# All q products of layer 1 ahead of its attention, and the transposes of the maxima one step later

## The chip, the cores and the metric

The kernel runs on the 8 cores of one Trainium2 chip. The time of a run is that of its slowest core, in microseconds (us) of device time. A core has TensorE (PE in the profile; PEld are its weight loads), VectorE (DVE), ScalarE (ACT), GpSimd (POOL) and SyncE (SP), which work side by side and wait for each other by semaphores. All cores run the same program: two cores share one batch, and each computes layers 0 to 2 for all 512 tokens of its batch and layer 3 for its own 256.

## The reference

Four cross-attention layers in a row, batch 4, width 512, float32:

```
x = layer0(x, ctx)      # layernorm, 16 heads of 32, 512 keys of ctx; + MLP 512 -> 2048 -> 512 (gelu)
x = layer1(x, ctx)      # 32 query heads of 16 in 8 groups, 8 key heads, additive mask; layernorm after
x = layer2(x, ctx)      # 16 heads of 32, keys and values from layernorm(ctx); + tanh(gate) * out
x = layer3(ctx, x)      # queries from x, 1024 keys: x and ctx; rmsnorm, MLP
# attention of each layer
q, k, v = x @ Wq + bq, ctx @ Wk + bk, ctx @ Wv + bv
out = softmax(q k^T * scale + mask) v @ Wo + bo + x
```

## The kernel before

**Products.** Every product of float32 operands is made of three matmuls of halves (high*high, high*low, low*high; lines 1005 to 1007), since the matmuls run on rounded operands: `ACT` rounds to the high half, `DVE` or `POOL` subtracts for the low half. A product has four chunks of the 512 rows, three matmuls each, and each chunk can be a step of its own, `("part", step, c)`: a piece, as it is called below.

**Attention.** A unit of layer 1 is one of 8 key heads with its 4 query heads; layers 0, 2 and 3 have four units of four heads. Before a unit's scores the maximum of each query's scores is taken: TensorE makes the scores with the queries on the partitions, VectorE reduces them to a column of `mcol`. This happens in two ways. Early maxima (`emax`, lines 1098 and 1520) are made two tiles at a time, a pair, in the `score_banks`, before the attention starts. Late ones (`max`, lines 1116 and 1539) are made in a ring of two banks between the attention's own steps. In layer 1 VectorE also adds the mask, and takes one half of a pair after the other (line 1529). When a unit's last maximum is there, `maxT` (lines 1125 and 1556) transposes `mcol` on TensorE, VectorE makes the rows `nm_hi` and `nm_lo` of it, and SP copies them by two DMAs into the stack of the queries (line 874), where the scores find them as further rows of the product. TensorE's first score of a unit waits for these two DMAs (`mrow_in`).

The attention itself goes by groups, one for each unit and 128 keys: two steps of scores (`score`, line 1154), the exponentials on ScalarE (`pt`, line 1358), and `pv` (line 1184 in layer 1). A step of scores in layer 1 gets its mask either by ScalarE, which places it into the banks ahead (line 1264), or, for two of eight, by four matmuls (lines 1166 and 1167).

**Order.** `layer_steps` (line 142) writes one list of steps; every engine walks it and takes the steps that are its own, so the order of the list is the order of each engine. `WOVEN` (line 117) names the products ahead of an attention, in order; `EARLY` says how many pairs of maxima are made there; `in_parts` (line 104) puts one pair behind each piece once `FIRST` pieces are through. In layer 1 only the first unit's pairs went through `in_parts`, starting with the 16th piece; two further pairs and one v product followed. `FILL` (line 126) says how many steps (late maxima, `maxT`, and what `Q1_AT` and `K3_AT` insert) each group of the attention takes between its scores and its `pv`. The q products of layer 1's units 4 and 5 (q2) and 6 and 7 (q3) were such steps. `with_splits` (line 285) then places the loads of weights (issued by ScalarE, line 737) and their splits (line 1320 on ScalarE, line 741 on POOL or VectorE) by rules: a load goes where the slot's former weights have had their last use, the splits some time behind it.

**Parts.** A q or k product is taken from its bank by ScalarE into a pair of part buffers (`part_full`, `part_high`), POOL makes the low half, and SP copies both by DMA into the stack. `PARTS_OF` (line 341) gives the buffers of each product, `STACKS_AT` (line 361) moves the DMAs of a product to another step of SP's walk.

Of the kernel before, what the change touches and what calls it, by code (L numbers as in the profile page):

```python
# [28 lines left out]
F32 = mybir.dt.float32  # L29
# [10 lines left out]
NC = D // P  # L40
# [6 lines left out]
PTB = 4  # L47
# [56 lines left out]
def in_parts(main, between, first):  # L104
    out, pieces, gap = [], iter(between), 0
    for step in main:
        for c in range(NC):
            out.append(("part", step, c) if c < NC - 1 else step)
            gap += 1
            if gap > first:  # L110
                out += next(pieces, [])
    return out + [s for piece in pieces for s in piece]
# [2 lines left out]


WOVEN = ("q0 q1 v0 q2 v1 q3 v2 v3",
         "q0 q1 v3 v1",
         "q0 k1 q2 q1 k2 k3 q3",
         "k0b q0 v4 k1 q1 k1b k2b q2 k2 v5 v6 q3 v7")  # L120
FIRST = (15, 15, 12, 20)
EARLY = (16, 10, 16, 16)

Q1_AT = (30, 65)
K3_AT = (3, 5)
FILL = ((3, 3, 4, 3, 4, 4, 2, 3, 4, 4, 0, 0, 0, 0, 0, 0),
# [3 lines left out]

# [11 lines left out]
def layer_steps(L):  # L142
    n = L.n
    if n == 1:
        pairs = [(u, j, t, 0) for u in range(L.units) for j in range(2) for t in range(NT)]
    else:
        pairs = [(u, j, t, h) for u in range(L.units) for j in range(4) for t in range(0, L.qt, 2) for h in range(L.halves)]


    def closes(u, j, t, h):  # L150
        return [("maxT", n, u)] if (u, j, t, h) == [p for p in pairs if p[0] == u][-1] else []

    def early(count):
        return [[("emax", n, *p)] + closes(*p) for p in pairs[:count]]

    def late(count):
        out = []
        for u, j, t, h in pairs[count:]:
            second = ("max", n, u, j + 2, t, h) if n == 1 else ("max", n, u, j, t + 1, h)
            out += [("max", n, u, j, t, h), second] + closes(u, j, t, h)  # L160
        return out

    def q(u):
        return ("q", n, u)

    def k(u, h=0):
        return ("k", n, u, h)

    def v(t, layer=n):
        return ("v", layer, t)  # L170

    woven = []
    for name in WOVEN[n].split():
        at = int(name[1])
        woven.append(q(at) if name[0] == "q" else k(at, len(name) - 2) if name[0] == "k" else v(at, 3 if n == 1 else n))
    if n == 0:
        done = EARLY[n]
        steps = []
        for c in range(NC):
            steps.append(("ctx", c))  # L180
            steps += [("part", k(u), c) if c < NC - 1 else k(u) for u in range(2)]
        steps += [k(2), ("stats", 0, "x"), ("norm", 0, "x"), k(3)] + [("xT", 0, "z", c) for c in range(NC)] + [("keys",)]
        steps += in_parts(woven, early(done), FIRST[n])
    elif n == 1:
        done = EARLY[n]
        steps = turns_between([("xT", 1, "x", c) for c in range(NC)], [v(0, 3)])
        first_unit = len([p for p in pairs if p[0] == 0])
        steps += in_parts(woven, early(done)[:first_unit], FIRST[n])
        steps += [s for piece in early(done)[first_unit:] for s in piece]
        steps += [("part", v(2, 3), c) for c in range(NC - 1)] + [v(2, 3)]  # L190
    elif n == 2:
        done = EARLY[n]
        steps = [("aT", 0), ("aT", 1)]
        for c in range(NC):
            steps += [("part", s, c) if c < NC - 1 else s for s in (k(0), v(0))] + ([("aT", c + 2)] if c + 2 < NC else [])
            steps += [("norm", 1, "out")] if c == 1 else []
        steps += [v(1), v(2)] + turns_between([("xT", 2, "z", c) for c in range(NC)], [v(3)])
        pieces = early(done)
        for t in range(NT):
            pieces[2 * t + 2].append(("scaled", 2, t))  # L200
        steps += in_parts(woven, pieces, FIRST[n])
    else:
        done = EARLY[n]
        steps = turns_between([("xT", 3, "x", c) for c in range(NC)], [k(0)])
        steps += in_parts(woven, early(done), FIRST[n])

    groups = [(u, kt) for u in range(L.units) for kt in range(L.kt)]
    fill = late(done)
    for place, step in {1: [(Q1_AT[0], q(2)), (Q1_AT[1], q(3))], 3: [(K3_AT[0], k(3)), (K3_AT[1], k(3, 1))]}.get(n, []):
        fill.insert(place, step)  # L210
    counts = FILL[n]
    assert sum(counts) == len(fill)
    per = 4 // L.heads
    steps += [("biased", n, "o")] if n < 2 else []
    steps += [("score", n, 0, i) for i in range(per)]
    for g, (u, kt) in enumerate(groups):
        part = fill[sum(counts[:g]):sum(counts[:g + 1])]
        ahead = [("score", n, *divmod(per * (g + 1) + i, L.slots)) for i in range(per)] if g + 1 < len(groups) else []
        steps += part[0:1] + ahead[0:1] + part[1:2] + ahead[1:2] + (part[2:] if n in (1, 3) else part[2:3])
        steps += ([("pv_half", n, u, kt)] if n != 1 else []) + [("pv", n, u, kt)]  # L220
        if kt == L.kt - 1:
            steps.append(("heads", n, u))
        if kt == 1 and u and n != 1:
            steps.append(("at", n, u - 1))
        elif kt == 1 and u and n == 1 and u % 2 == 0:
            steps.append(("at", n, u - 1))
        steps += [] if n in (1, 3) else part[3:]
    steps.append(("at", n, L.units - 1))

    outs = [("o", n, t) for t in range(L.qt)]  # L230
    steps += [("part", o, c) for o in outs[:2] for c in range(NC - 1)] + outs

    if n in (0, 3):
        steps += [("norm", n, "mid")]
        if n == 0:
            steps += [("k", 1, 0, 0)] + [v(t, 1) for t in range(NT)]
        steps += [("xT", n, "mid", c) for c in range(NC)] + [("biased", n, "down")]
        if n == 0:
            steps.append(("ctx_in",))
        for i, name in enumerate(MLP_ORDER):  # L240
            f = int(name[-1])
            steps += [("up", n, f, m) for m in range(NC)] if name[:2] == "up" else [("down", n, f)]
            if n == 0 and name == "up1":
                steps.append(("norm", 2, "ctx"))
            if n == 0 and name == "down1":
                steps.append(("mask_split",))
            if n == 0 and name == "down2":
                steps.append(("mask_in",))
        steps.append(("mlp_out", n))
    return steps  # L250
# [87 lines left out]

PARTS_OF = ((0, 1, 2, 3, 4, 5), (0, 1), (0, 1, 4), (0, 1, 2, 3, 4, 5))

def parts_used():
    used = {}
    for L in LAYERS:
# [12 lines left out]

STACKS_AT = {("k", 0, 1, 0): (), ("k", 0, 2, 0): (), ("k", 0, 3, 0): (),
             ("q", 0, 0): (("q", 0, 0), ("k", 0, 1, 0)), ("q", 0, 1): (("q", 0, 1), ("k", 0, 2, 0)),
             ("q", 0, 2): (("q", 0, 2), ("k", 0, 3, 0))}

# [6 lines left out]
def build(nc, A, out):  # L371
    ctx = ExitStack()
# [4 lines left out]
    def sem(name):  # L377
        s = ctx.enter_context(nc.semaphore(name))
        sems.append(s)
        return s  # L380

    with ctx:
# [3 lines left out]
        def place(name, shape, dt=F32):  # L386
            at = -(-nc.sbuf_base // 32) * 32
            return at, sb(name, shape, dt)

        def over(name, shape, at, dt=F32R):  # L390
            return nc.alloc_sbuf_tensor_at(name, shape, dt, offset=at)
# [7 lines left out]
        at_at, at = place("at", [P, NC, S])  # L399
        v_base, v = place("v", [P, 8, D])  # L400
# [11 lines left out]
        parts = [(sb(f"part_full{i}", [P, S]), sb(f"part_high{i}", [P, S])) for i in range(2)]  # L412
# [21 lines left out]
        at_high = over("at_high", [P, NC, S], wide_at + NC * S * 4)  # L434
        at_low = over("at_low", [P, NC, S], at_at)
        k_late = [over("k_late0", [P, 4, S], ctx_at + NC * S * 4), over("k_late1", [P, 4, S], ctx_at)]
        hid_high = over("hid_high", [P, 2, NC, S], pt_at)
        hid_low = over("hid_low", [P, 2, NC, S], wide_at)
        mask_raw = over("mask_raw", [P, NC, S], qs_at, F32)
# [64 lines left out]
        norm_done = sem("norm_done")  # L504
        var_done, rstd_done = sem("var_done"), sem("rstd_done")
        hi_done, lo_done = sem("hi_done"), sem("lo_done")
        split_stacked = [sem(f"split_stacked{i}") for i in range(2 + PTB)]
        krows_in, rows1_in = sem("krows_in"), sem("rows1_in")
        krow3_in = [sem(f"krow3_in{i}") for i in range(UB)]
        values1_out, joined = sem("values1_out"), sem("joined")  # L510
# [15 lines left out]
        N_BIASED, biased = {}, 0  # L526
# [1169 lines left out]
```

## Time and profile before

| | |
|---|---|
| median of 3 runs | 774.68 us (772.53 to 797.24) |
| the profiled execution | 780.77 us |
| its span on the slowest core (core 6) | 778.6 us; all cores 766.7 to 778.6 |
| busy: PE, DVE, ACT, POOL | 682.1 (88%), 434.4 (56%), 376.2 (48%), 160.9 us (21%) |
| granted TensorE clock, mean of the cores | 0.935 to 0.950 |
| bytes moved | 69.35 MB in 38479 packets |

All rows below are of core 6. A start is in us from the span's start; `x8` is a number of merged instructions, and `[1.32 <-DVE mcol L1533]` says that the engine sat idle for 1.32 us ahead of the row, and that what ended this was VectorE's line 1533. A granted clock of 1.00 is 2.4 GHz; the lower level is 1.2 GHz, so 0.58 is a mixture of both.

### The profile page before, as it was taken

How to read it: one execution, taken by the hardware profiler on the slowest of the kernel's cores; microseconds unless marked ns; L12 is line 12 of the kernel's file. 1: busy time of each engine (PE TensorE's matmuls, PEld its weight loads, DVE VectorE, ACT ScalarE, POOL GpSimd, SP SyncE). 2: the span in 40 equal slices, each digit the busy share in tenths (PEclk: the TensorE clock that was granted, in tenths of full speed). 3: DMA queues.
4: the chain of work that ended last, by engine and by line, in shares of the span. 5: the costliest groups of instructions: out<-in, count | busy, mean ns of one | idle time of the engine just before them, and what ended most of it. 6: DMA issues, size and time to landing. Idle time of an engine off the chain costs nothing.

```text
span 778.6 us, 10158 instructions; the slowest of 8 cores (766.7 to 778.6 us)
## 1 busy us (share of the span) xinstructions
PE 682.1 (88%) x3648; PEld 433.6 (56%) x3648; DVE 434.4 (56%) x820; ACT 376.2 (48%) x507; POOL 160.9 (21%) x140
## 2 busy tenths in 40 slices
PE   6778999899999878888788889879998889897798
PEld 4555334778888643333333466634357666554787
DVE  4757662568541376676664364936424833753663
ACT  5503664052431436777977424256625125752541
POOL 2303421112003700010321012736102111310100
PEclk9889999899999969999977999989999999999799
DMA  8396000483333610011100133770006636100440
GB/s 264 69 222 188 31 2 1 121 231 109 108 109 110 174 50 7 2 56 57 53 2 2 33 88 87 164 218 2 2 2 160 153 106 200 27 3 0 172 152 28
DMA packets 38479, 69.35 MB, mean 89 GB/s; under 512 B 3358, under 2 KB 6111, under 8 KB 38432
## 3 DMA queue, kind: packets, MB, share of 16 engines
q1 hardware_dynamic: 23120, 38.83, 19.9%
q10 hardware_dynamic: 15312, 29.89, 11.8%
q8 instruction: 31, 0.51, 0.3%
q14 instruction: 16, 0.13, 0.1%
HBM read 40.75 MB, written 0.52 MB: 53 GB/s over the span
## 4 chain that ended last, share of the span: by engine, by line
PE 59%; DVE 18%; DMA 9%; ACT 6%; issue 5%; POOL 1%; SPq 1%; ACTq 0%; DVEq 0%; POOLq 0%
PE bank L1005 8%; PE bank L1007 7%; PE bank L1006 7%; PE score_banks L1154 6%; PE bank L1123 5%; PE bank L1205 5%; DVE mcol L1533 5%; PE bank L1207 4%; PE bank L1184 3%; ACT pt L1358 3%; PE score_banks L1246 3%; PE score_banks L1248 3%; PE score_banks L1247 3%; DVE bank L1547 2%; DMA w<-in_down 2%
## 5 line engine op out<-in xcount | busy, mean ns | idle before, releaser
L1358 ACT ACTIVATE pt<-score_banks 128x1024 f32<-128x1024 f32 x160 | 159.6, 1019 | 96.0 <-PE score_banks L1154 80.7
L1547 DVE CUSTOM_DVE_ANT_0 bank<-bank,wide 128x512 f32<-128x512 f32 x108 | 73.4, 708 | 32.1 <-PE bank L1123 31.6
L1550 DVE TENSOR_REDUCE mcol<-bank 128x1 f32<-128x512 f32 x96 | 64.6, 686 | 47.5 <-PE bank L1123 46.8
L1320 ACT ACTIVATE w_high<-w 128x512 fp32r<-128x512 f32 (+1 forms) x116 | 67.1, 615 | 37.8 <-DMA w<-in_o 11.3
L1005 PE MATMUL bank<-x_high,w_high 128*128 128x512 f32 (+1 forms) x208 | 77.4, 372 | 3.8 <-ACT denT L1380 1.1
L1006 PE MATMUL bank<-x_high,w_low 128*128 128x512 f32 (+1 forms) x208 | 75.0, 361 | 0.0
L1007 PE MATMUL bank<-x_low,w_high 128*128 128x512 f32 (+1 forms) x208 | 74.8, 360 | 0.0
L741 POOL TENSOR_TENSOR w_low<-w,w_high 128x512 fp32r<-128x512 f32 (+1 forms) x44 | 53.6, 1234 | 80.1 <-ACT w_high L1320 79.8
L1533 DVE TENSOR_REDUCE mcol<-score_banks 128x2 f32<-128x1024 f32 x48 | 56.5, 1223 | 23.9 <-PE score_banks L1113 23.9
L932 POOL TENSOR_TENSOR part_full<-part_full,part_high 128x512 fp32r<-128x512 f32 (+1 forms) x21 | 26.5, 1263 | 175.8 <-ACT part_high L1340 175.8
L741 DVE TENSOR_TENSOR w_low<-w,w_high 128x512 fp32r<-128x512 f32 x72 | 53.1, 766 | 16.3 <-ACT w_high L1320 16.1
L1264 ACT ACTIVATE score_banks<-mask_raw 128x1024 f32<-128x1024 f32 x48 | 49.3, 1028 | 18.7 <-DVE mcol L1529 17.2
L1123 PE MATMUL bank<-ks 64*128 64x512 f32 x108 | 47.1, 493 | 12.3 <-DVE mcol L1547 10.6
L1205 PE MATMUL bank<-pt,v 128*32 128x512 f32 (+1 forms) x512 | 55.4, 504 | 1.4 <-ACT pt L1358 0.7
L1154 PE MATMUL score_banks<-qs,ks 99*128 99x512 f32 (+1 forms) x192 | 51.2, 373 | 5.8 <-ACT pt L1358 4.4
L1578 DVE STREAM_TRANSPOSE denT<-bank 128x512 f32<-128x512 f32 (+1 forms) x20 | 13.3, 663 | 74.9 <-PE bank L1207 50.2
L1207 PE MATMUL bank<-pt,ones 128*32 128x512 f32 (+1 forms) x512 | 53.9, 493 | 0.0
L1005 PEld LDWEIGHTS bank<-x_high,w_high 128*128 128x128 f32 x208 | 41.6, 200 | 14.3 <-issue 2.8
L1123 PEld LDWEIGHTS bank<-ks 64*128 64x128 f32 x108 | 19.4, 198 | 52.6 <-issue 52.2
L1154 PE MATMUL score_banks<-ks 64*128 64x512 f32 x128 | 40.1, 508 | 9.1 <-ACT score_banks L1264 5.0
L1006 PEld LDWEIGHTS bank<-x_high,w_low 128*128 128x128 f32 x208 | 41.7, 201 | 5.1
L1007 PEld LDWEIGHTS bank<-x_low,w_high 128*128 128x128 f32 x208 | 41.5, 199 | 5.4
(171 smaller groups left out, 1252.3 us busy)
## 6 DMA issues: line engine op xcount, KB each, us to landing
w<-in_up ACTq DMA_DIRECT2D x7, 1024.0 KB, 6.2
ks<-part_high SPq DMA_DIRECT2D x24, 256.0 KB, 4.3
w<-in_down ACTq DMA_DIRECT2D x6, 1024.0 KB, 5.3
ks<-pt SPq DMA_DIRECT2D x18, 256.0 KB, 4.0
w<-in_o ACTq DMA_DIRECT2D x4, 1024.0 KB, 8.9
qs<-part_high SPq DMA_DIRECT2D x14, 256.0 KB, 4.3
ks<-part_full SPq DMA_DIRECT2D x12, 256.0 KB, 4.5
w<-in_q ACTq DMA_DIRECT2D x3, 1024.0 KB, 6.9
```

Of the source, the lines that this page charges most:

```text
L741: return engine.tensor_tensor(low, whole, high.bitcast(F32), ALU.subtract)
L1005: nc.tensor.matmul(o, high, m_high, start=(c == 0), stop=False)
L1006: nc.tensor.matmul(o, low, m_high, start=False, stop=False)
L1007: last = nc.tensor.matmul(o, high, m_low, start=False, stop=(c == NC - 1))
L1123: nc.tensor.matmul(o[:, :], q_head(g, j)[rows, t * P:(t + 1) * P], k_of(g, h, kh)[rows, :], start=True, stop=True).then_inc(ring_full[Fals ...
L1154: last = nc.tensor.matmul(o, k_of(g, kt // NT, kh)[rows, kt % NT * P:(kt % NT + 1) * P], q_head(g, j)[rows, 0:L.queries], start=n != 1 or ...
L1205: nc.tensor.matmul(num[rows, 0:L.queries], v_at(n, kt)[:, f0:f0 + 32], p_, start=kt == 0, stop=kt == L.kt - 1)
L1207: last = nc.tensor.matmul(den[rows, 0:L.queries], ones[:, :], p_, start=kt == 0, stop=kt == L.kt - 1)
L1320: nc.scalar.activation(high_of[SLOT[i]][:, c, 0:width(i)], weight_slot(i)[:, c, :], ACT.Copy).then_inc(w_high_done, 1)
L1358: nc.scalar.activation(pt[:, i % PTB], score_banks[:, 2 * (i % 2):2 * (i % 2) + 2, :], ACT.Exp, scale=L.scale).then_inc(exp_done, 1)
L1533: nc.vector.tensor_reduce(mcol[:, g % 2, h, L.qt * j + t:L.qt * j + t + 2], early_bank(e), AX.X, ALU.max).then_inc(emax_done, 1)
L1547: nc.vector.tensor_tensor_reduce(bank[:, :], bank[:, :], wide[:, 0, t, :], 1.0, LOWEST, ALU.add, ALU.max, col).then_inc(free_of(step), 1)
```

## The change

1. **Layer 1's q2 and q3** are made ahead of the attention, behind q1 and one v product. The pairs of maxima, now 12 in place of 10, stand one behind each piece from the 13th piece on, all through `in_parts`. `Q1_AT` is gone.
2. **Two more part buffers**, chunks 2 and 3 of `at` (the attention's output, written only from unit 4 on) with their halves in `at_high`, hold q2 and q3. SP stacks q2 at the end of unit 1 and q3 at the end of unit 3.
3. **`maxT` of early units** stands one pair later, and that of the last early unit is the first fill step of the attention (layers 0, 2 and 3 too).
4. **`FILL` of layer 1** has 111 steps in place of 117, four a group but for three groups; the first group of the other layers has one more.
5. **The bias additions ahead of `down`** (POOL) stand behind `up1`, and in layer 0 behind the layernorm of ctx.
6. By the placement rules the load of weight 16 (layer 2's k) and its splits, and the splits of 17 (layer 2's v), move from units 3 to 5 of layer 1 to its first groups, as the slot of q's weights comes free sooner.

```diff
 WOVEN = ("q0 q1 v0 q2 v1 q3 v2 v3",
-         "q0 q1 v3 v1",
+         "q0 q1 v3 q2 q3 v1 v2",
-FIRST = (15, 15, 12, 20)
-EARLY = (16, 10, 16, 16)
+FIRST = (15, 12, 12, 20)
+EARLY = (16, 12, 16, 16)
-Q1_AT = (30, 65)
 FILL = (...
-        (6, 5, 4, 5, 4, 5, 4, 5, 4, 4, 4, 5, 4, 5, 4, 5, 4, 4, 4, 5, 4, 4, 4, 5, 4, 4, 2, 0, 0, 0, 0, 0),
+        (4, 4, 4, 4, 4, 4, 4, 4, 4, 4, 4, 4, 4, 4, 4, 4, 4, 4, 5, 4, 4, 4, 5, 4, 4, 4, 5, 0, 0, 0, 0, 0),
...
     def early(count):
-        return [[("emax", n, *p)] + closes(*p) for p in pairs[:count]]
+        out, closing = [], []
+        for p in pairs[:count]:
+            out.append([("emax", n, *p)] + closing)
+            closing = closes(*p)
+        return out
 
     def late(count):
-        out = []
+        out = closes(*pairs[count - 1])
...
-        first_unit = len([p for p in pairs if p[0] == 0])
-        steps += in_parts(woven, early(done)[:first_unit], FIRST[n])
-        steps += [s for piece in early(done)[first_unit:] for s in piece]
-        steps += [("part", v(2, 3), c) for c in range(NC - 1)] + [v(2, 3)]
+        steps += in_parts(woven, early(done), FIRST[n])
...
-    for place, step in {1: [(Q1_AT[0], q(2)), (Q1_AT[1], q(3))], 3: [(K3_AT[0], k(3)), (K3_AT[1], k(3, 1))]}.get(n, []):
+    for place, step in {3: [(K3_AT[0] + 1, k(3)), (K3_AT[1] + 1, k(3, 1))]}.get(n, []):
...
-        steps += [("xT", n, "mid", c) for c in range(NC)] + [("biased", n, "down")]
+        steps += [("xT", n, "mid", c) for c in range(NC)]
...
-            if n == 0 and name == "up1":
-                steps.append(("norm", 2, "ctx"))
+            if name == "up1":
+                steps += ([("norm", 2, "ctx")] if n == 0 else []) + [("biased", n, "down")]
...
-PARTS_OF = ((0, 1, 2, 3, 4, 5), (0, 1), (0, 1, 4), (0, 1, 2, 3, 4, 5))
+PARTS_OF = ((0, 1, 2, 3, 4, 5), (0, 1, 0, 6, 7), (0, 1, 4), (0, 1, 2, 3, 4, 5))
...
-             ("q", 0, 2): (("q", 0, 2), ("k", 0, 3, 0))}
+             ("q", 0, 2): (("q", 0, 2), ("k", 0, 3, 0)),
+             ("q", 1, 2): (), ("heads", 1, 1): (("q", 1, 2),), ("q", 1, 3): (), ("heads", 1, 3): (("q", 1, 3),)}
...
+        parts += [(at[:, c, :], at_high[:, c, :].bitcast(F32)) for c in (2, 3)]
```

TensorE ahead of layer 1's attention, before: the end of one v product, the pairs of maxima in `score_banks`, the transpose (line 1134), and the start of the next v product.

```order
L1005 MATMUL bank<-w_high,ctx_high 128x512
L1006 MATMUL bank<-w_high,ctx_low 128x512
L1007 MATMUL bank<-w_low,ctx_high 128x512
L1113 MATMUL score_banks<-ks 128x512 x16
L1134 MATMUL bank<-ident,mcol 16x128
L1113 MATMUL score_banks<-ks 128x512 x4
```

The same place now (the lines are two further on): pieces of q3 (`x_high`) and of a v product, each followed by one pair.

```order
L1007 MATMUL bank<-x_high,w_high 128x512
L1008 MATMUL bank<-x_high,w_low 128x512
L1009 MATMUL bank<-x_low,w_high 128x512
L1115 MATMUL score_banks<-ks 128x512 x2
L1007 MATMUL bank<-w_high,ctx_high 128x512
L1008 MATMUL bank<-w_high,ctx_low 128x512
L1009 MATMUL bank<-w_low,ctx_high 128x512
L1115 MATMUL score_banks<-ks 128x512 x2
L1136 MATMUL bank<-ident,mcol 16x128
```

Before, 20 matmuls of maxima stood together with the transpose among them; now there is a piece ahead of every pair, and a piece and a pair stand between a unit's last maximum and its transpose.

TensorE in layer 1's attention around the transpose of unit 5, before: a late maximum (line 1123), scores (1154), the transpose, the last scores of the group, two maxima and `pv` (1184).

```order
L1123 MATMUL bank<-ks 128x512
L1154 MATMUL score_banks<-ks 128x512 x2
L1134 MATMUL bank<-ident,mcol 16x128
L1154 MATMUL score_banks<-ks 128x512 x2
L1123 MATMUL bank<-ks 128x512 x2
L1184 MATMUL bank<-pt,vone 32x512 x4
L1123 MATMUL bank<-ks 128x512
L1154 MATMUL score_banks<-ks 128x512 x2
```

Now:

```order
L1156 MATMUL score_banks<-ks 128x512 x2
L1125 MATMUL bank<-ks 128x512 x2
L1136 MATMUL bank<-ident,mcol 16x128
L1186 MATMUL bank<-pt,vone 32x512 x4
L1125 MATMUL bank<-ks 128x512
L1156 MATMUL score_banks<-ks 128x512 x2
```

The last row of each is the first score that needs the rows of this transpose. Between the two stood a step of scores, three maxima and `pv`; now there are `pv` and one maximum.

ScalarE at the start of layer 1's attention, before: two masks are placed, then exponentials (line 1358), the load of weight 17, and further masks.

```order
L1264 ACTIVATE score_banks<-mask_raw 128x1024 [waits emax_done]
L1264 ACTIVATE score_banks<-mask_raw 128x1024
L1358 ACTIVATE pt<-score_banks 128x1024 [waits pv_done,score_full]
L737 DMA w<-in_v 128x4x512 [waits ring_full]
L1358 ACTIVATE pt<-score_banks 128x1024 [waits pv_done,score_full]
L1264 ACTIVATE score_banks<-mask_raw 128x1024 [waits exp_done]
```

Now (`w_in1` is the landing of the load two rows above the second exponential):

```order
L1360 ACTIVATE pt<-score_banks 128x1024 [waits pv_done,score_full]
L739 DMA w<-in_k 128x4x512 [waits ring_full]
L739 DMA w<-in_v 128x4x512 [waits ring_full]
L1360 ACTIVATE pt<-score_banks 128x1024 [waits pv_done,score_full]
L1266 ACTIVATE score_banks<-mask_raw 128x1024 [waits exp_done]
L1322 ACTIVATE w_high<-w 128x512 [waits w_in1]
L1360 ACTIVATE pt<-score_banks 128x1024 [waits pv_done,score_full]
```

The load of weight 16 (`in_k`) and its first split now stand ahead of the third exponential.

## Rows read from the trace of the kernel before

**Rows 1.** Stretches: length, busy us of PE, PEld, DVE, ACT, POOL; clock, DMA share.

```profile
269.40:287.10 17.70, 11.79 (x35) 6.40 (x34) 14.35 (x43) 1.97 (x2) 4.84 (x4) 0.58 0.07 27
287.10:440.00 152.90, 127.65 (x588) 51.59 (x587) 92.48 (x251) 119.95 (x129) 20.38 (x16) 0.90 0.10 29
```

**Rows 2.** Timeline, maxima ahead of layer 1: start, duration, engine, line, operation.

```profile
270.07 0.69 DVE L1529 CUSTOM_DVE_ANT_0 score_banks<-score_banks,wide 128x512 f32<-128x512 f32 x1
...
280.41 0.14 DVE L1529 DVE_READ_ACCUMULATOR2_ANT mcol<- 128x1 f32 x1
...
281.75 0.70 DVE L1529 CUSTOM_DVE_ANT_0 score_banks<-score_banks,wide 128x512 f32<-128x512 f32 x1
```

**Rows 3.** Timeline: the last v product, the first mask and the first score.

```profile
282.07 0.79 PE L1005 MATMUL bank<-w_high,ctx_high 128*128 128x512 f32 x1
...
284.49 1.03 ACT L1264 ACTIVATE score_banks<-mask_raw 128x1024 f32<-128x1024 f32 x1 [17.22 <-DVE mcol L1529]
...
287.10 0.73 PE L1154 MATMUL score_banks<-ks 64*128 64x512 f32 x4
```

**Rows 4.** Timeline, TensorE: q0 and q1 start, twelve matmuls apart.

```profile
258.17 0.40 PE L1005 MATMUL bank<-x_high,w_high 128*128 128x512 f32 x1
...
260.90 0.39 PE L1005 MATMUL bank<-x_high,w_high 128*128 128x512 f32 x1
```

**Rows 5.** Timeline, maxima ahead of layer 2: eight pairs, the transpose, the next pairs.

```profile
485.28 9.39 DVE L1533 TENSOR_REDUCE mcol<-score_banks 128x2 f32<-128x1024 f32 x8 [8.57 <-PE score_banks L1113]
...
494.72 0.28 PE L1134 MATMUL bank<-ident,mcol 128*16 128x128 f32 x1 [1.32 <-DVE mcol L1533]
...
496.20 9.39 DVE L1533 TENSOR_REDUCE mcol<-score_banks 128x2 f32<-128x1024 f32 x8 [0.57 <-PE score_banks L1113]
```

**Rows 6.** Waits of TensorE's transposes in the span: total us, times, longest.

```profile
PE bank L1134 <- DVE mcol L1533: 5.3, 4, 1.3
PE bank L1134 <- DVE mcol L1537: 4.7, 2, 2.3
```

**Rows 7.** Timeline, TensorE: pv of groups (3,0), (3,1), (3,2), (4,0), (4,1), (4,2) in layer 1.

```profile
352.13 1.06 PE L1184 MATMUL bank<-pt,vone 128*32 128x512 f32 x8
...
356.99 1.06 PE L1184 MATMUL bank<-pt,vone 128*32 128x512 f32 x8
...
362.95 1.06 PE L1184 MATMUL bank<-pt,vone 128*32 128x512 f32 x8
...
372.55 1.06 PE L1184 MATMUL bank<-pt,vone 128*32 128x512 f32 x8
...
376.04 1.06 PE L1184 MATMUL bank<-pt,vone 128*32 128x512 f32 x8
...
379.86 1.06 PE L1184 MATMUL bank<-pt,vone 128*32 128x512 f32 x8
```

**Rows 8.** Timeline, TensorE: a transpose and its score; the last unit's score.

```profile
341.11 0.27 PE L1134 MATMUL bank<-ident,mcol 128*16 128x128 f32 x1 [0.67 <-DVE mcol L1547]
...
344.48 0.50 PE L1154 MATMUL score_banks<-ks 64*128 64x512 f32 x2 [0.43 <-DMA ks<-nm_lo]
...
423.36 0.80 PE L1154 MATMUL score_banks<-ks 64*128 64x512 f32 x2 [1.55 <-DMA ks<-nm_lo]
```

**Rows 9.** Waits of TensorE from 287 to 440 us: its ring of late maxima.

```profile
PE bank L1123 <- DVE mcol L1547: 10.6, 24, 0.9
```

**Rows 10.** DMA issues: KB, us from issue to landing.

```profile
w<-in_k ACTq DMA_DIRECT2D x1, 1024.0 KB, 5.3
```

**Rows 11.** Timeline, ScalarE at the attention's start: the third and the fifth exponential.

```profile
290.58 1.01 ACT L1358 ACTIVATE pt<-score_banks 128x1024 f32<-128x1024 f32 x1
...
296.70 1.03 ACT L1358 ACTIVATE pt<-score_banks 128x1024 f32<-128x1024 f32 x1 [3.11 <-PE score_banks L1154]
```

**Rows 12.** Timeline, VectorE ahead of layer 3's MLP: two like halvings.

```profile
723.50 1.37 DVE L1503 TENSOR_TENSOR x_low<-rden,x_high 128x256 fp32r<-128x256 f32 x1
...
725.10 0.43 DVE L1503 TENSOR_TENSOR x_low<-denT,x_high 128x256 fp32r<-128x256 f32 x1
```

More of the change, by code:

```diff
@@ L117 @@
 WOVEN = ("q0 q1 v0 q2 v1 q3 v2 v3",
-         "q0 q1 v3 v1",
+         "q0 q1 v3 q2 q3 v1 v2",
          "q0 k1 q2 q1 k2 k3 q3",
          "k0b q0 v4 k1 q1 k1b k2b q2 k2 v5 v6 q3 v7")
-FIRST = (15, 15, 12, 20)
-EARLY = (16, 10, 16, 16)
-Q1_AT = (30, 65)
+FIRST = (15, 12, 12, 20)
+EARLY = (16, 12, 16, 16)
 K3_AT = (3, 5)
-FILL = ((3, 3, 4, 3, 4, 4, 2, 3, 4, 4, 0, 0, 0, 0, 0, 0),
[3 rows of a table removed]
+FILL = ((4, 3, 4, 3, 4, 4, 2, 3, 4, 4, 0, 0, 0, 0, 0, 0),
[3 rows of a table added]
 def turns_between(turns, products):
@@ L506, in build @@
         hi_done, lo_done = sem("hi_done"), sem("lo_done")
-        split_stacked = [sem(f"split_stacked{i}") for i in range(2 + PTB)]
+        split_stacked = [sem(f"split_stacked{i}") for i in range(4 + PTB)]
         krows_in, rows1_in = sem("krows_in"), sem("rows1_in")
```

4 rows, old and new, of the table FILL are left out of this document.

## The prediction, written before the changed kernel ran

> **What bounds the kernel now.** I read the stretches of the stage first. In layer 1's attention TensorE is busy 127.65 of 152.90 us at a granted clock of 0.90, ScalarE 119.95, VectorE 92.48: nobody is full, so the engines wait for each other in turns [rows 1]. In the stretch ahead of it, where the first ten pairs of maxima are taken, TensorE is busy only 11.79 of 17.70 us and its clock is 0.58 [rows 1]. The timeline says why: VectorE takes one half of a pair every 0.65 us without a gap from 270.07 to 280.55 (16 halves, 1.30 us a pair), and then takes no maximum for 1.20 us, around the first transpose [rows 2]. Behind it the last v product takes from 282.07 to 287.10, at the lower clock; the masks had begun to be placed at 284.49 [rows 3]. At full clock such a product takes 2.73 us [rows 4].
>
> The same loop in layer 2 is woven with pieces of products: VectorE takes 8 pairs in 9.39 us (1.17 each), and only at the transpose TensorE sits 1.32 us and VectorE 1.53 us (494.67 to 496.20) [rows 5]. The waits of TensorE's transposes in total: four of 1.32 (5.3 us, layers 0 and 2) and two of 2.3 (4.7 us, layer 3) [rows 6].
>
> **The change, part by part.**
>
> Transposes moved back, layers 0, 2, 3. TensorE now does one more piece and one more pair (together 1.17 us, as the pairs of rows 5 follow each other) before it waits for the same VectorE result. First transpose, layers 0 and 2: VectorE goes on with the next pair and owes only the two row halves, 0.65 us instead of 1.53: 0.9 us saved each, 1.8. Layer 3: 2.3 - 1.17 = 1.2 saved. Second transpose: in layer 0 the last v piece (0.68) fits into the wait: 0.7. In layer 2 nothing: the first score waits for all early maxima anyway, so the 1.32 stands there instead. In layer 3 four product pieces and more lie behind it, so all of the 2.3 is covered. Sum 6.0 us. Ends: 3 (only the 2.3 and 0.7 come through, elsewhere VectorE is next) and 10.0 (all of rows 6).
>
> Layer 1 ahead of its attention. Added: 24 matmuls of q2 and q3 (2 x 2.73 = 5.5 us of TensorE) and two pairs (2 x 1.30 of VectorE). TensorE has 16 pieces of 0.68 (a quarter of 2.73) and 12 pairs of 0.49 (1.17 less a piece) = 16.8 us, VectorE 12 pairs of 1.30, one v eviction and the row halves, each about as long as one half, 0.65 = 16.9 us. So VectorE carries it and the products ride below it, by next to nothing. Maxima now start three pieces (2 us) earlier in the order, but they need q0 stacked by DMA; I take 1 us earlier. 269.1 + 16.9 = 286.0, the first mask 1.03 us [rows 3], first score at about 287.1: where it is now. On a core whose v product runs at full clock today's first score would come at 284.46 + 1.03 = 285.5, so the change would cost 1.5 there. I take +0.5 (ends -0.5 and +2).
>
> Layer 1's attention. The q products: the step from one pv to the next took 5.96 us with a q product (356.99 to 362.95) and 3.82 in the like group without (376.04 to 379.86) [rows 7]: 2.1 each, 4.3 us for both. Fill steps: 117 become 111. Eleven fill steps above four a group go (two in group 0, one in each of nine), five come later (groups 18, 22, three in 26). A second-of-unit group with five cost 4.86 (352.13 to 356.99), with four 3.49 (372.55 to 376.04) [rows 7]: 1.4 for the fifth, twice, 2.7. The other nine I price at one VectorE half, 0.6: 5.4; the five that come, 3.0. Together -4.3 - 2.7 - 5.4 + 3.0 = -9.4.
>
> Given back: from transpose to the score that needs its rows it takes 3.4 us (341.11 to 344.48; VectorE, two DMAs on SP's queue, landing), and today TensorE fills all but 0.43 of it; in the last unit it waits 1.55 [rows 8]. In units 3 to 6 two scores and a maximum no longer lie between; a pv (1.0) and one or two maxima remain, so some 1.7 us of waiting: +1.3 four times, +0.5 in the last. The transpose follows its last maximum directly in units 4 to 7: +0.4 four times. Together +7.3. But behind a waiting TensorE VectorE catches up, and TensorE's ring waits, 10.6 us now [rows 9], partly go: I book +4.5.
>
> Weights 16 and 17 of layer 2 are now loaded at the attention's start, and ScalarE's first copy of 16 stands behind the second exp. Queued behind it are the exps and the masks that scores wait for. The load lands 5.3 us after its issue [rows 10]: issued some 1 us after the first score, at about 288, and needed where the third exp starts today (290.58), a stall near 3 us. ScalarE sits 3.11 us ahead of 296.70 anyway [rows 11], so most of it is covered: +1.0 (ends 0 and +4). The eight copies (0.6 each) leave the middle of the stage, where I book nothing. Attention in sum: -9.4 + 4.5 + 1.0 = -3.9.
>
> POOL's bias additions ("biased down") move behind up1. In layer 3 VectorE's halving at 723.50 took 1.37 us, its like 0.43 [rows 12], while POOL added; transposed tiles wait for it. It moves to where VectorE is splitting weights and TensorE has slack of a fraction: -0.5 (ends 0 and -0.9). In layer 0 nobody waited: 0. The Trainium skill (SBUF — State Buffer, SBUF: two separate sides) says of this pair of engines that the one that starts second blocks until the other's instruction ends, if VectorE reads two SBUF operands. The row agrees, 0.94 us longer; by the rule alone the same block is only moved, and the term would be 0 instead of -0.5.
>
> Sum: -6.0 + 0.5 - 3.9 - 0.5 = -9.9 us on the profiled 780.77 (span 778.6): 770.9. That execution is 6 us above the median 774.68 of the runs; against the median it is 764.8.
>
> **Rivals.**
>
> A. The forecast: 764.8, its own range 758 to 770. Chance 0.50.
>
> B. Slower side. The rows' round trip becomes the bound of layer 1: the full +7.3 counts, the nine maxima that go and the five that come are free (they hide under ScalarE, 119.95 busy us), the load lands 3 us later than rows 10 and stalls ScalarE by 4, and only 3 of the transposes come through. The mechanism is the round trip; it decides when TensorE waits over 2 us in five units. -3 + 1.5 - 4.3 - 2.7 + 7.3 + 4 = +2.8: 777.5. For it: 1.55 us of waiting in the one unit that is built so already. Against: ScalarE has a backlog of two scores when TensorE waits. Chance 0.22.
>
> C. The products in the maxima keep TensorE's clock at the upper level. The clock is 0.58 in the stretch now and 0.90 in the attention [rows 1]; at the lower level a v product took 5.0 instead of 2.73. If the attention went to 0.95 and the start came 1.5 us sooner, some 6 to 9 us more: 757. The Trainium skill (TensorE: Matmul & The Clock Gate, Part 1: The HAM clock gate) says that half clock is the default and activity lifts it; the pairs of rows 5, woven, kept 1.17 us each, which agrees. By that rule the stretch would go to full clock and the time to this rival's. Against: the new waits in units 3 to 7 are just the kind behind which it falls. Chance 0.18.
>
> D. The first stretch turns TensorE bound: at the lower clock 16.8 us become some 30, and the start slips by 5 to 10 us. Place: the wait for q0's rows ahead of the first pair. -9.9 + 8: 773. It decides from about 1.3 us a piece and pair. Chance 0.10.
>
> **The numbers.** Likeliest is A, 764.8. The range goes from C's far side to just short of B's: 754 to 777. Two per cent, about what a measurement of this kernel can tell from no change, is 15.5 us: faster than 759.2 is most of C and a bit of A, 0.20; slower than 790.2 only B with a bad load, 0.02; the rest 0.78.
>
> **What would show it.** Right: TensorE's idle ahead of the six transposes falls from 10.0 to about 3 to 4; the first score of layer 1 stays within 1 us relative to the first pair's start plus 18; no group of 5.96; attention about 149 us; waits of scores for the row DMAs rise from some 3 us to 8; ScalarE waits once for weight 16. Wrong: a clock below 0.8 in the woven stretch (D), TensorE idle of over 2 us ahead of the first score of every unit with a longer attention (B), or an attention under 143 us (C). What would overturn it most is a slow clock moved to another place, since 0.05 of clock over TensorE's 127.65 busy us of the attention is 6 us, over half of the forecast.

## The result and the profile after

Over many runs on one chip the changed kernel takes 781.92 us (median of 19 runs), the kernel before 777.27 us (19 runs): ratio 1.0056, 95% interval 1.0034 to 1.0078. The ratio leaves out the executions in which the cores of one die ran slow at a lower clock. That is 4.4 us slower, where 9.9 us less was forecast; the median lies outside the range of 754 to 777. The profiled execution has a span of 779.6 us on core 1, against 778.6 before on core 6, so the page alone would show next to nothing. The difference is read from stages.

This table is worked out from the timelines: distance in us between rows of TensorE, mean of the 8 cores, each kernel's profiled execution.

```
stage                                         before   after   difference
first pair to first score, layer 0             25.28   22.64     -2.6
attention of layer 0                           60.42   64.45     +4.0
o, kv products and MLP of layer 0             119.92  121.54     +1.6
last down of layer 0 to first score, layer 1   35.80   35.48     -0.3
attention of layer 1                          151.11  153.66     +2.6
first pair to first score, layer 2             21.24   20.90     -0.3
first pair to first score, layer 3             33.85   29.35     -4.5
```

First score and last pv of layer 1 on core 6 are now 289.7 and 444.7. The stretch ahead of it and the attention, with the columns of [rows 1]:

```profile
269.90:289.70 19.80, 18.88 (x76) 10.02 (x74) 18.30 (x53) 5.31 (x8) 10.03 (x8) 1.00 0.17 52
289.70:444.70 155.00, 130.92 (x553) 49.56 (x553) 88.96 (x243) 118.30 (x126) 17.82 (x14) 0.78 0.09 28
```

The clock changed places. The woven stretch ran at 0.58 and now runs at 1.00; the attention behind it ran at 0.90 and now runs at 0.78, and TensorE is busy longer in it (126.66 us up to its last pv at 439.01, now 130.92) although two q products are gone. TensorE's waits from 289 to 445 us (total, times, longest), with [rows 9] now its first line:

```profile
PE bank L1125 <- DVE mcol L1549: 9.0, 14, 2.2
PE bank L1136 <- DVE mcol L1549: 6.1, 7, 1.2
PE score_banks L1156 <- ACT score_banks L1266: 4.8, 9, 1.0
PE score_banks L1156 <- DMA ks<-nm_lo: 3.9, 6, 1.2
```

As a mean of the cores TensorE sat idle 24.5 us in this attention before and sits 24.4 now: late maxima 12.1, now 9.0; transposes 3.5, now 5.6; rows' DMAs 2.9, now 4.4. So the waits moved and their sum stayed; the stage is longer because TensorE is slower. Single cores show what that is worth. This is the attention, first score to last pv, on core 1 of the kernel before, core 0 of the changed one and core 6 of the changed one (columns as in [rows 1]):

```profile
287.43:441.83 154.40, 128.79 (x581) 52.03 (x580) 92.94 (x251) 119.83 (x130) 20.38 (x16) 0.88 0.10 29
288.90:438.66 149.76, 120.46 (x551) 46.52 (x552) 89.02 (x243) 117.86 (x126) 17.83 (x14) 0.87 0.09 29
289.69:444.69 155.00, 130.92 (x551) 49.56 (x551) 88.97 (x243) 118.31 (x126) 17.82 (x14) 0.78 0.09 28
```

At a like clock (0.88 and 0.87) the changed attention is 4.6 us shorter: TensorE is busy 8.3 us less and idle 3.7 us more (29.3 against 25.6). From 0.87 to 0.78 it is 5.2 us longer: 10.5 busy us more, half of which fall into time that core 0 spends waiting (its 29.3 us against 24.1).

A place on TensorE's timeline where this is seen, units 4 and 5:

```profile
384.74 0.37 PE L1136 MATMUL bank<-ident,mcol 128*16 128x128 f32 x1 [1.16 <-DVE mcol L1549]
385.04 1.94 PE L1186 MATMUL bank<-pt,vone 128*32 128x512 f32 x8
386.90 0.79 PE L1125 MATMUL bank<-ks 64*128 64x512 f32 x1
388.17 1.22 PE L1156 MATMUL score_banks<-ks 64*128 64x512 f32 x3 [0.48 <-DMA ks<-nm_lo]
...
390.33 0.76 PE L1125 MATMUL bank<-ks 64*128 64x512 f32 x1 [0.52 <-DVE mcol L1549]
391.02 1.93 PE L1186 MATMUL bank<-pt,vone 128*32 128x512 f32 x8
...
397.37 1.06 PE L1186 MATMUL bank<-pt,vone 128*32 128x512 f32 x8
```

The transpose, now directly behind its last two maxima, waits 1.16. The pv right behind it takes 1.94 in place of 1.06, and so does the next; the waits of 0.48 for the rows and of 0.52 in the ring come only then. On seven of the eight cores the granted clock falls within 0.7 us of the end of the transpose's wait (0.90 to 1.20), at the transposes of units 4 to 7; core 0 does so at the last two of them. Windows of core 6 show it coming back (columns as in [rows 1]):

```profile
388.00:398.00 10.00, 8.61 (x35) 3.56 (x35) 6.31 (x17) 5.97 (x7) 0.00 (x0) 0.66 0.00 0
398.00:408.00 10.00, 8.49 (x44) 3.12 (x38) 6.43 (x20) 8.64 (x9) 0.00 (x0) 0.86 0.01 2
408.00:418.00 10.00, 8.85 (x28) 3.37 (x29) 7.09 (x17) 4.68 (x5) 1.28 (x1) 0.63 0.01 2
418.00:428.00 10.00, 8.50 (x46) 3.01 (x45) 7.05 (x22) 9.39 (x11) 1.28 (x1) 0.88 0.01 2
428.00:438.00 10.00, 8.89 (x34) 2.77 (x30) 0.97 (x2) 6.54 (x8) 0.00 (x0) 0.50 0.01 2
```

**The start of that attention.** ScalarE (core 6): the load of weight 16, the mask, and the first copy of 16, which waits 3.02 us ahead of the third exponential.

```profile
290.24 0.37 ACTq L739 DMA_DIRECT2D w<-in_k  x1
...
292.38 1.03 ACT L1266 ACTIVATE score_banks<-mask_raw 128x1024 f32<-128x1024 f32 x1
296.43 0.63 ACT L1322 ACTIVATE w_high<-w 128x512 fp32r<-128x512 f32 x1 [3.02 <-DMA w<-in_k]
296.97 1.01 ACT L1360 ACTIVATE pt<-score_banks 128x1024 f32<-128x1024 f32 x1
```

**Layer 3** (core 6). The waits of 2.3 us ahead of both transposes [rows 6] are gone:

```profile
618.52 0.70 PE L1115 MATMUL score_banks<-ks,qs 97*128 97x512 f32 x2 [0.96 <-DVE mcol L1535]
619.06 0.28 PE L1136 MATMUL bank<-ident,mcol 128*8 128x128 f32 x1
...
637.61 0.27 PE L1136 MATMUL bank<-ident,mcol 128*8 128x128 f32 x1
```

**Layer 0's attention**, where 4.0 us were lost, in two places: 2.3 at its start and 1.6 in the middle. Up to the second pv it takes 10.7 us as a mean of the cores, against 8.4 before. On seven of the eight cores of the changed kernel the clock falls there, and on none of the kernel before: on core 0 the first score waits 1.60 us for the rows' DMAs and the first pv takes 1.94 us. That these waits made it fall is not shown. The middle is shown on core 6, the core whose start stayed at full clock. TensorE before, a wait of 1.30 us for a late maximum, and pv at full clock behind it:

```profile
107.15 0.47 PE L1123 MATMUL bank<-ks,qs 97*128 97x512 f32 x1 [1.30 <-DVE mcol L1550]
107.55 1.06 PE L1205 MATMUL bank<-pt,v 128*32 128x512 f32 x8
108.43 1.04 PE L1207 MATMUL bank<-pt,ones 128*32 128x512 f32 x8
```

Now, the same group:

```profile
107.38 0.47 PE L1125 MATMUL bank<-ks,qs 97*128 97x512 f32 x1 [1.80 <-DVE mcol L1552]
107.78 1.61 PE L1207 MATMUL bank<-pt,v 128*32 128x512 f32 x8
109.14 1.95 PE L1209 MATMUL bank<-pt,ones 128*32 128x512 f32 x8
```

VectorE tells why the wait grew. Before, the subtraction of a weight stood behind the maximum that TensorE needed:

```profile
106.35 0.65 DVE L1550 TENSOR_REDUCE mcol<-bank 128x1 f32<-128x512 f32 x1
106.93 1.47 DVE L741 TENSOR_TENSOR w_low<-w,w_high 128x512 fp32r<-128x512 f32 x1
```

Now it stands ahead of the reciprocals and of that maximum:

```profile
104.31 0.68 DVE L743 TENSOR_TENSOR w_low<-w,w_high 128x512 fp32r<-128x512 f32 x1
104.91 0.71 DVE L1580 STREAM_TRANSPOSE denT<-bank 128x512 f32<-128x512 f32 x1
...
106.58 1.99 DVE L1552 TENSOR_REDUCE mcol<-bank 128x1 f32<-128x512 f32 x3
```

The splits of weights are placed by the running time of the steps, so one more step at the front moved them all. From this late maximum to the next one it took 2.25 us before and takes 3.65 now: 0.5 us more of waiting, and 1.4 us more at half clock behind it. The length of the wait alone does not settle it: core 1 of the kernel before waits 1.30 us there and its pv takes 1.94, and core 2 of experiment one waits 1.79 us and its pv takes 1.06.

**Layer 0's MLP** (core 6). POOL's bias additions now run beside VectorE's normalisation of ctx, and TensorE waits for the split weight behind it. POOL, VectorE and TensorE:

```profile
192.09 5.54 POOL L966 TENSOR_TENSOR x<-x,row_a 128x512 f32<-128x512 f32 x4
```

```profile
192.16 5.76 DVE L1441 TENSOR_SCALAR v<-v,mv,rstd 128x512 f32<-128x512 f32 x4 [1.12 <-POOL rstd L923]
198.06 2.50 DVE L743 TENSOR_TENSOR w_low<-w,w_high 128x512 fp32r<-128x512 f32 x4
```

```profile
198.81 0.50 PE L1007 MATMUL bank<-x_high,w_high 128*128 128x512 f32 x1 [2.59 <-DVE w_low L743]
```

### The profile page after: what moved, and what is told of

Read it like the earlier page. It is cut to its first block, busy times and chain, and to the rows that moved or that the text cites. A ratio compares the mean times of both kernels' runs of the same rounds, so it can differ in the third digit from the quotient of the medians.

```text
span 779.6 us, 10156 instructions; the slowest of 8 cores (765.9 to 779.6 us)
## 1 busy us (share of the span) xinstructions
PE 691.3 (89%) x3648; PEld 432.2 (55%) x3648; DVE 432.3 (55%) x820; ACT 376.8 (48%) x507; POOL 160.3 (21%) x140
## 4 chain that ended last, share of the span: by engine, by line
PE 57%; DVE 14%; issue 10%; DMA 8%; ACT 6%; POOL 2%; SPq 1%; DVEq 0%; ACTq 0%; POOLq 0%
PE bank L1007 7%; PE score_banks L1156 7%; PE bank L1009 7%; PE bank L1008 7%; PE bank L1207 5%; PE bank L1125 5%; PE bank L1209 5%; ACT pt L1360 3%; PE bank L1186 3%; PE score_banks L1249 2%; PE score_banks L1250 2%; PE score_banks L1248 2%; PE score_banks L1115 2%; DVE bank L1549 2%; DMA w<-in_o 2%
## 5 line engine op out<-in xcount | busy, mean ns | idle before, releaser
L1549 DVE CUSTOM_DVE_ANT_0 bank<-bank,wide 128x512 f32<-128x512 f32 x104 | 70.6, 709 | 36.9 <-PE bank L1125 36.5
L743 DVE TENSOR_TENSOR w_low<-w,w_high 128x512 fp32r<-128x512 f32 x72 | 50.2, 725 | 17.8 <-ACT w_high L1322 17.5
L1209 PE MATMUL bank<-pt,ones 128*32 128x512 f32 (+1 forms) x512 | 55.7, 507 | 0.0
L1156 PE MATMUL score_banks<-ks 64*128 64x512 f32 x128 | 43.4, 548 | 9.7 <-ACT score_banks L1266 5.2
L1156 PEld LDWEIGHTS score_banks<-qs,ks 99*128 99x128 f32 x192 | 33.1, 193 | 23.8 <-ACT pt L1360 13.2
L934 POOL TENSOR_TENSOR part_full<-part_full,part_high 128x512 fp32r<-128x512 f32 (+1 forms) x19 | 23.9, 1258 | 102.5 <-ACT part_high L1342 102.4
L1186 PE MATMUL bank<-pt,vone 128*32 128x512 f32 x256 | 44.4, 773 | 0.4 <-ACT pt L1360 0.4
```

Source lines behind the costliest of these rows:

```text
L743: return engine.tensor_tensor(low, whole, high.bitcast(F32), ALU.subtract)
L1156: last = nc.tensor.matmul(o, k_of(g, kt // NT, kh)[rows, kt % NT * P:(kt % NT + 1) * P], q_head(g, j)[rows, 0:L.queries], start=n != 1 or ...
L1186: last = nc.tensor.matmul((num, den)[u % 2][32 * j:32 * j + 32, :], vone[:, kt, u // 2, u % 2 * 32:u % 2 * 32 + 32], pt[:, (i + j % 2) % P ...
L1209: last = nc.tensor.matmul(den[rows, 0:L.queries], ones[:, :], p_, start=kt == 0, stop=kt == L.kt - 1)
L1549: nc.vector.tensor_tensor_reduce(bank[:, :], bank[:, :], wide[:, 0, t, :], 1.0, LOWEST, ALU.add, ALU.max, col).then_inc(free_of(step), 1)
```

## The experiments

All four ran on another chip, where the kernel before has a median of 789.35 us (35 runs), so only ratios are compared. In their profiles four to six cores ran layer 0 at a clock near 0.80, whatever the order; stages of layer 0 are therefore compared over the other cores (clock 0.92 or more in its attention).

**One: the transposes alone.** The kernel before, with only the third item of the change, in layers 0, 2 and 3.

```diff
+LAG = (0, 2, 3)
-FILL = ((3, 3, 4, ...     (3, 4, 3, ...     (0, 0, 0, 2, ...
+FILL = ((4, 3, 4, ...     (4, 4, 3, ...     (1, 0, 0, 2, ...
+        if n not in LAG:
+            return [[("emax", n, *p)] + closes(*p) for p in pairs[:count]]
+        out, closing = [], []
...
-        out = []
+        out = closes(*pairs[count - 1]) if n in LAG else []
...
-    for place, step in {1: [(Q1_AT[0], q(2)), (Q1_AT[1], q(3))], 3: [(K3_AT[0], k(3)), (K3_AT[1], k(3, 1))]}.get(n, []):
+    for place, step in {1: [(Q1_AT[0], q(2)), (Q1_AT[1], q(3))], 3: [(K3_AT[0] + 1, k(3)), (K3_AT[1] + 1, k(3, 1))]}.get(n, []):
```

> The kernel before with only the transposes of the maxima moved one step later, in layers 0, 2 and 3; layer 1, its weights and the bias additions stay as before. Theory: the transposes are the good part of the change. By the stages of the two traces layer 3 gives 4.5 us, layer 2 0.3, and layer 0 gains 2.6 ahead of its attention and loses all of it inside, where a wait of 1.8 us of TensorE for a maximum at 105 us is followed by a stretch at half clock. So about -3 us against before, ratio 0.996. Rival 1 (my forecast): all of the -6.0 comes, 0.992. Rival 2: the loss in layer 0 is larger than the gain in layer 3 and what a stage gains is lost behind it: 1.000.

Measured: 0.9935 (0.9883 to 0.9987), 786.46 us: a gain of under one per cent, with an interval that ends below 1. First pair to first score is 20.90 in layer 2 and 29.31 in layer 3, as in the changed kernel. Theory and forecast both lie in the interval, and 1.000 does not. The transposes' part is a gain, and the loss is elsewhere. Its profiled execution (779.26 us) is one of its shortest.

**Two: layer 1 alone.** All of the change's layer 1 (products, pairs, parts, fill, weight 16), with the transposes of the other layers and the bias additions as before.

```diff
 (changed kernel)
+LAG = (1,)
-FILL = ((4, 3, 4, ...     (4, 4, 3, ...     (1, 0, 0, 2, ...
+FILL = ((3, 3, 4, ...     (3, 4, 3, ...     (0, 0, 0, 2, ...
...
-        steps += [("xT", n, "mid", c) for c in range(NC)]
+        steps += [("xT", n, "mid", c) for c in range(NC)] + [("biased", n, "down")]
...
-            if name == "up1":
-                steps += ([("norm", 2, "ctx")] if n == 0 else []) + [("biased", n, "down")]
+            if n == 0 and name == "up1":
+                steps.append(("norm", 2, "ctx"))
```

> The kernel before with only layer 1 changed: q2 and q3 ahead of the attention, 12 pairs woven, its transposes a step later, its fill steps and the loads and splits of weights 16 and 17 that follow from them. Layers 0, 2, 3 and the bias additions as before. Theory: layer 1's part is a loss of 6 to 8 us (the attention lost 2.6 us where -3.9 was forecast, and the rest of +4.4 + 3 comes with it): ratio 1.008 to 1.010; the attention of layer 1 is at a granted clock near 0.80. Rival: it is worth the -3.9 + 0.5 forecast, and the loss lies elsewhere (layer 0): 0.996.

Measured: 1.0064 (1.0019 to 1.0108), 793.16 us. The rival, that layer 1 is worth what I forecast, falls: its attention takes 154.9 us at a clock of 0.77 to 0.83, against 148.8 us at 0.90 to 0.94 in experiment one on the same chip. This is the loss. Its size is a little under what the theory gave. The difference of 6 us between the two profiles is an upper end, since experiment two's execution (798.76 us) was its longest and experiment one's one of its shortest; without cores 0 and 3 of experiment two (158.2 and 161.4 us) its mean is 153.2.

**Three: weight 16 late.** The changed kernel, with the load of weight 16 and the splits of 16 and 17 in units 3 to 5 again.

```diff
-LOADS = {(0, "o"): ("score", 0, 0, 0),
+LOADS = {(0, "o"): ("score", 0, 0, 0), (2, "k"): ("pv", 1, 3, 1),
```

> The changed kernel with the load and splits of weight 16 and the splits of 17 back in units 3 to 5 of layer 1. Theory: ScalarE's stall behind the landing of weight 16 and the eight copies between the first masks and exponentials make the first unit of layer 1 longer (21.9 us against 19.8 before, first step 7.3 against about 5, fourth 6.8 against 4.9): without them the first unit falls to about 18.5 and the kernel is 3 us faster than the changed one, ratio about 1.002 to before. Rival: what the stall costs is covered, as the masks and exponentials wait for TensorE there: 0 to -1, ratio 1.005. The clock of the attention stays at 0.78 by both.

Measured: 0.9955 (0.9919 to 0.9991), 787.29 us. Time in us from one pv to the next, summed over groups of layer 1 (mean of 8 cores; 32 groups, group 0 counted from the first score, group 31 left out):

```
groups            0-4    5-12   13-24   25-30
before          26.71   40.23   59.52   23.25
changed         27.80   37.33   61.98   25.12
weight 16 late  22.56   35.80   65.74   24.14
```

The first five groups fall by 5.2 us, more than expected: the step to the second pv, 7.3 to 8.0 us on seven cores of the changed kernel, is 3.5 on seven cores here. Of the 5.2 us 1.7 are waits of TensorE (idle 5.9 us in the changed kernel, 4.2 here) and 3.5 are busy time, at a granted clock of 0.96 where the changed kernel has 0.83. But it costs 3.8 us in groups 13 to 24, and not by the copies. TensorE of core 0, and the issue of the load:

```profile
351.71 0.27 PE L1136 MATMUL bank<-ident,mcol 128*16 128x128 f32 x1 [0.90 <-DVE mcol L1549]
351.91 1.07 PE L1186 MATMUL bank<-pt,vone 128*32 128x512 f32 x8
352.91 0.49 PE L1125 MATMUL bank<-ks 64*128 64x512 f32 x1
358.37 0.79 PE L1156 MATMUL score_banks<-ks 64*128 64x512 f32 x2 [4.97 <-DMA ks<-nm_lo]
```

```profile
351.01 0.37 ACTq L739 DMA_DIRECT2D w<-in_k  x1
```

The load of 1 MB is issued 1.7 us ahead of the two small row DMAs (SyncE issues them at 352.69 and 353.23), and the score waits 4.97 us for them, where the same score waits 0.4 to 0.7 on seven cores of the changed kernel (1.5 on core 0). Over the 8 cores this wait is 1.5 to 5.0 us; waits for rows make up 4.8 us in groups 13 to 24, and 1.7 in the changed kernel. Before, three more steps lay between transpose and score and hid such a delay. That the load delays the rows is the reading of these rows; it was not moved once more to test it. The clock of the attention is 0.83 to 0.84, not 0.78 as I had expected of both theories. Against the changed kernel the gain is not read from the ratios, which are of different chips, but from the stage: 153.7, now 149.7.

**Four: the bias additions early.** The changed kernel, with the fifth item of the change undone.

```diff
-        steps += [("xT", n, "mid", c) for c in range(NC)]
+        steps += [("xT", n, "mid", c) for c in range(NC)] + [("biased", n, "down")]
...
-            if name == "up1":
-                steps += ([("norm", 2, "ctx")] if n == 0 else []) + [("biased", n, "down")]
+            if n == 0 and name == "up1":
+                steps.append(("norm", 2, "ctx"))
```

> The changed kernel with the bias additions ahead of down back at their old place. Forecast: +0.5 us against the changed kernel (layer 3's halving again beside them). Rival: the additions behind up1 are what made layer 0's MLP 1.6 us longer, as POOL's splits of weights wait behind them: -1.5 us. Neither: 0.

Measured: 0.9956 (0.9911 to 1.0001), 786.52 us; the changed kernel has 1.0056, on its own chip. The changed kernel was not run on this one, and experiments three and four both lie 0.01 below its ratio, more than their stages explain (4.0 and 2.7 us), so the ratios alone do not say what these two items cost. The stages do. On cores alike, layer 0's o, kv products and MLP take 119.8 us in experiment three, which has the additions late, and 116.8 to 117.5 in the three kernels that have them early: 2.7 us, so the forecast of +0.5 falls. On the slow-clocked cores of the same profiles it is 124.9 against 121.4 to 121.7. TensorE's wait of 2.59 us is there on all cores of the changed kernel and on the four alike cores of experiment three (1.92 to 2.37 us on its other four), and on no core of a kernel with early additions. VectorE's normalisation in this kernel (core 1), the columns as above:

```profile
192.13 2.30 DVE L1441 TENSOR_SCALAR v<-v,mv,rstd 128x512 f32<-128x512 f32 x4 [1.13 <-POOL rstd L923]
194.57 2.50 DVE L743 TENSOR_TENSOR w_low<-w,w_high 128x512 fp32r<-128x512 f32 x4
```

2.30 us against 5.76: with POOL adding beside it, 3.5 us more. The rival's mechanism was wrong (TensorE waits for no split of POOL's in this stage, but for one of VectorE's), its sign was right, and its size (1.5) a little over half.

## Why the prediction was wrong, point by point

**Transposes, layer 3** (-3.5 forecast): -4.5. All of both waits of 2.3 went, where I let 1.2 of the first stand. **Layer 2** (-0.9): -0.3; the wait went to the first score, as I said of the second transpose, but the first gave less too.

**Transposes, layer 0** (-1.6 forecast): this step failed. Over the cores that are alike, of all six profiles, the stage ahead of the attention falls from 25.2 to 22.7 us, even more than forecast, and the attention grows from 60.5 to 64.3: +1.2 in sum. What I left out is that the wait goes on to the first score and the attention's start then runs at half clock on most cores, and that a step more at the front shifts the splits of weights on VectorE, so that one of them stands ahead of a maximum that TensorE waits for, with half clock behind that too. On cores that run at 0.80 there anyway the sum is -2.1 (27.5 + 67.9 in experiment two against 23.9 + 69.3), nearer to the forecast, as less clock is left to lose.

**Layer 1 ahead of the attention** (+0.5): -0.3 to -0.4 from the last down on. The stretch is 19.16 us, not 17; it starts 2.35 us sooner, as three pieces fewer stand ahead of the pairs. I had called TensorE and VectorE even, at 16.8 and 16.9 us; they are, but each has more: 18.88 and 18.30 busy us of 19.80. Rival C's condition was met in this stretch (clock 1.00), and the rule of the Trainium skill (TensorE: Matmul & The Clock Gate, Part 1: The HAM clock gate), that half clock is the default and activity lifts it, agrees there. Rival C's price was not met, since the attention lost what C wanted it to gain. Rival D's clock did not come.

**Layer 1's attention** (-3.9 forecast): this is the step that decided. Stages with and without it: 153.8 us (mean of the changed kernel and of experiments two and four) against 150.0 (before and experiment one): +3.8, so it missed by 7.7 us. What failed is the sum's silence on the clock: it priced every term as if TensorE kept its 0.90, and booked nothing for a fall behind the new waits. By its terms:

- The q products, -4.3: they came through, nearly (-3.8). The steps of 5.9 us that held them (groups 6 and 14) are 3.8 and 4.3.
- The fifth maxima, -2.7 and -5.4: not there. Groups 5 to 12 gave 2.9 us (against experiment one: 1.3 in experiment two, 2.3 in four) with the q product's 2.1 among them. The step of group 5, five maxima before and four now, took 5.1 and takes 4.9. The maxima had been hidden.
- Round trip and transposes, +4.5: their waits together grew by only 3.6 us on TensorE (3.5 to 5.6 and 2.9 to 4.4), and its ring gave back 3.1. As a mean of the cores they were priced too high. On core 0, which kept 0.87, TensorE's idle time is 3.7 us above the like core of before, near the 4.5: a slower TensorE hides what it waits for. Of rival B's mechanism, the waits for rows over 2 us, nothing is seen in the changed kernel beyond 1.6.
- Weight 16, +1.0: its wait of 3.02 us lay in my range, but the load and the copies together cost 5.2 us in the first groups, by experiment three, five times what I booked: 1.7 us of waits and 3.5 us in which TensorE was busy longer, at the lower clock. For the units they left I booked nothing; by the same experiment a return there costs 3.8 us.
- What I did not put in the sum: the clock, 0.91 as a mean of the cores before and 0.80 after. Its price can be read from two cores of one execution: core 0 has 0.87, 120.5 busy us and 149.8 us of attention, core 6 has 0.78, 130.9 and 155.0. An estimate from these two for the fall from 0.91 to 0.80: 12 busy us, but only some 6 us of the stage, as the rest fills waits. That is most of the 7.7. The work did go, as core 0 shows against the like core of before (-4.6, where -3.9 was forecast); the clock took it back. That the other terms add up to near the forecast there is luck in part, as the fifth maxima gave nothing.

The prediction named this as what could overturn it most ("a slow clock moved to another place", 6 us for 0.05: about right in busy us, and twice what it costs in the stage's time), gave it no chance of its own, and let rival C have only the good side of it. That is its main fault.

**Bias additions** (-0.5 and, in layer 0, 0): the step failed twice. In layer 0 it costs 2.7 us. In layer 3 nothing was moved at all in time. VectorE and POOL of the changed kernel, core 6:

```profile
722.56 1.37 DVE L1505 TENSOR_TENSOR x_low<-rden,x_high 128x256 fp32r<-128x256 f32 x1
724.16 0.43 DVE L1505 TENSOR_TENSOR x_low<-denT,x_high 128x256 fp32r<-128x256 f32 x1
```

```profile
719.14 0.71 POOL L923 TENSOR_TENSOR rstd<-var,minus_half 128x2 f32<-128x2 f32 x1 [19.05 <-DVE var L1418]
721.02 2.62 POOL L966 TENSOR_TENSOR x<-x,row_a 128x512 f32<-128x512 f32 x2 [1.18 <-DVEq L1444]
```

The halving still takes 1.37 [rows 12], since POOL has nothing to do between the old place and the new and starts as soon as its operands are there. In layer 0 it did have something in between, the normalisation of ctx, and so the additions came to stand right beside it. The prediction said that the rule of the Trainium skill (SBUF — State Buffer, SBUF: two separate sides) would make the term 0, the block being only moved; the row of layer 0 shows a block moved to where it costs more, and it shows it for an instruction of VectorE that reads one tile and two columns (`v`, `mv`, `rstd`).

**The sum.** Layer 0 +1.2 and +2.7, layer 1 -0.4 and +3.8, layer 2 -0.3, layer 3 -4.5: +2.5 us by stage means; the ratio says 4.4 (2.6 to 6.1). The time is the slowest core's, and each of these stages varies by some us between cores with the clock, so the rest is not assigned. Product of experiments one and two: 0.9935 x 1.0064 = 0.9999; that is the kernel of experiment four, which has 0.9956, within the intervals.

**What stays open.** Why the clock of layer 1's attention fell is shown only as a sequence: each fall around units 4 to 7 comes with the transpose's wait (0.90 to 1.20 us), on seven cores of eight. Whether these waits did it, or the lack of the dense q products between them, was not separated. Transposes two maxima later with fives spread evenly, which would tell it, were not run; nor was the changed kernel on the experiments' chip; nor were layer 3's transposes alone, which by the stages should be as good as experiment one or better.

## What to carry to other kernels

Where TensorE is busy 85% of a stage and its clock already varies, a change that removes work from it can be paid back by the clock: price the clock as a term with two signs, from two cores of one execution that differ in it, and in the time of the stage, not in busy time. A place in a queue's order is not a time: ask what the engine does between the old place and the new (if nothing, the move changes nothing; if something, ask what it will now run beside). And where a planner places other work by the length of the steps, even a step moved by one place moves that work onto the path elsewhere; compare the engine that answers TensorE, not only TensorE.

## What the runs showed of the hardware

- At one place in layer 0 a wait of TensorE of 1.30 us left pv at 1.06 us on seven of eight cores of the kernel before and was followed by 1.94 on core 1; waits of 1.8 us there were followed by a fall of the clock on all eight cores of the changed kernel, but not on core 2 of experiment one.
- The same eight matmuls of pv take 1.06 or 1.94 us within one execution; cores of one execution differ by 0.09 of clock in the same stage (core 0 against core 6), and so by 10 busy us, but by 5.2 us in the stage's length.
- VectorE's normalisation of four tiles takes 2.30 us alone and 5.76 beside POOL's additions (5.54 us for four).
- The row DMA issued at 365.34 on core 6 of the changed kernel had landed at 367.05, 1.7 us later; in experiment three, on core 0, it took 5.1 us (353.23 to 358.37) where a load of 1 MB had been issued 2.2 us before it on ScalarE's queue, and 2.9 to 3.2 us on the other seven cores.
